# A rebuilt opening, last batch and tail in a fused cross-attention and expert-routing kernel

## What was changed

- Opening: the setup block is gone. Constants come in one packed transfer from the host, weights are laid out per partition ahead of the launch, x is loaded in 4 KB rows. Each engine does its part of the setup inside the main block: LN1 of batch 0 and its turns come first, then the weight halves (two operations for each half instead of 4 or 16), with waits at the first use of each. The bias row (bv Wo + bo) is computed by TensorE in batch 0 at step 6.
- Last batch: LN2 writes to the free tile `pr` and so doesn't wait for the store of x2; the second pair of turns goes to the free bank TP[1] and is copied by VectorE; the logits of three of the four batches are computed at step 8 in bank S[1], those of the last at step 15.
- Expert stage: w1 of an expert comes as one transfer of 4 MB, in 32 KB rows for each partition; the rows of merged are turned in a matching stride. Picked rows return in the drain of attention; outs in one transfer of 16 KB rows instead of four of 2 KB rows; the tanh of both gates is computed in the opening.
- The result is stored in 4 KB rows instead of 2 KB.

```diff
@@ -95,31 +99,33 @@
 
         slot = PER * n + i
         if i < KC:
-            src = w1[e, P * i:P * i + P, :]
+            src = w1[e, 0:D, :].rearrange("(p s) n -> s p n", p=P)[i]
         else:
             c = i - KC
             src = w2[e, D * c:D * c + D, :].rearrange("(p s) n -> p (s n)", p=P)
         sp.dma_start(self.ring[:, slot, :], src).then_inc(self.piece_in[slot], 16)
 
 
+    def load_w1(self, sp, w1, e, n):
+
+        sp.dma_start(self.ring[:, PER * n:PER * n + KC, :].rearrange("p s n -> p (s n)"),
+                     w1[e, 0:D, :].rearrange("(p s) n -> p (s n)", p=P)).then_inc(self.piece_in[PER * n], 16)
+
+
...
+        x2_end = pr[:].rearrange("p a c t -> p (a c t)").rearrange("p (t n) -> p t n", t=TT)
...
+            sp.dma_start(pack[:], consts).then_inc(pack_in, 16)
+            load(xt, x[0], x_in)
+            sp.dma_start(raw[0], wq).then_inc(load_w[0], 16)
+            load(ct, ctx[0], c_in)
+            sp.dma_start(raw[1], wk).then_inc(load_w[1], 16)
+            sp.dma_start(raw[2], wv).then_inc(load_w[2], 16)
+            sp.dma_start(bo_row, bo.rearrange("(a n) -> a n", a=1)).then_inc(bo_in, 16)
+            sp.dma_start(raw[3], wo).then_inc(load_w[3], 16)
+            sp.wait_ge(xT_mm, 2)
+            load(xt, x[1], x_in)
...
+            sp.wait_ge(p_out, 16 * (NG - 1))
+            sp.dma_start(sh.pk[:, 0:NG - 1, :], picked_dram[:, 0:NG - 1, :]).then_inc(sh.p_in, 16)
             sp.wait_ge(x2_out, 16 * B)
             sp.wait_ge(o_mm, 2 * B)
             pieces_to(6, 7, 12)
             sp.wait_ge(p_out, 16 * NG)
             pieces_to(13)
+            sp.dma_start(sh.pk[:, NG - 1, :], picked_dram[:, NG - 1, :]).then_inc(sh.p_in, 16)
...
+            def high_weights(i):
+
+                act.wait_ge(load_w[i], 16)
+                for k in (0, KH):
+                    act.activation(weights[i][:, 0, k:k + KH, :], raw[i][:, k:k + KH, :], ACT.Copy,
+                                   scale=SCALE if i == 0 else 1.0).then_inc(split_hi, 1)
+
+            act.wait_ge(pack_in, 16)
+            act.activation(sh.tanh[:], pack[:, PACK - 2:PACK], ACT.Tanh).then_inc(tanh_out, 1)
+            act.activation(q_bias[:], pack[:, 0:HB], ACT.Copy, scale=SCALE).then_inc(tanh_out, 1)
+            act.preload_act_table_set("natural_log_exp_and_others")
+            act.wait_ge(const, 3)
+            norm_guess(0, n1_mom, n1_guess, ln1)
+            for i in range(4):
+                high_weights(i)
+            act.wait_ge(tanh_out, 2)
             run_batches(act, step)
...
+                        if b < B:
+                            after(dve, x2_out, 16 * b)
+                            norm_apply(b - 1, x2[:, q, :, :], ln2, n2_step, n2_out)
+                        else:
+                            after(dve, turned, H * B)
+                            norm_apply(b - 1, x2[:, q, :, :], ln2, n2_step, n2_out, x2_end)
...
+                    if s == 14 and b == B:
+                        after(dve, x2T_mm, 2 * B)
+                        after(dve, m_out, 16 * (NG - 1))
+                        nc.vector.tensor_copy(x2T[GB - 1][:, 2:4, :].rearrange("p a t -> p (a t)"),
+                                              TP[1][:, :]).then_inc(x2T_out, 1)
...
+            def low_weights(n):
+
+                for k in (0, KH):
+                    dve.wait_ge(split_hi, 2 * n + 1 + k // KH)
+                    nc.vector.scalar_tensor_tensor(weights[n][:, 1, k:k + KH, :], raw[n][:, k:k + KH, :],
+                                                   SCALE if n == 0 else 1.0, weights[n][:, 0, k:k + KH, :], ALU.mult,
+                                                   ALU.subtract).then_inc(split_lo, 1)
+
+            dve.wait_ge(x_in, 16)
+            for t in range(TT):
+                norm_sums(0, t, xt, ln1, n1_sum, n1_mom)
+            norm_step(0, ln1, n1_guess, n1_step)
+            norm_apply(0, xt, ln1, n1_step, n1_out)
+            both_halves(0, 0, xT, xT_mm, xT_hi, xT_lo)
+            both_halves(0, 1, xT, xT_mm, xT_hi, xT_lo)
+            for n in range(3):
+                low_weights(n)
+            dve.wait_ge(tanh_out, 2)
+            step(-1, -1, 3)
+            low_weights(3)
+            dve.wait_ge(pack_in, 16)
+            for kk in range(KC):
+                last = nc.vector.tensor_copy(bv_wide[:, kk, :], bv_col[:, kk:kk + 1].broadcast_to([P, P]))
+            last.then_inc(setup_v, 1)
+            for b in range(0, B + 2):
+                step(b, b // GB, b % GB)
...
+            def turn_tiles(src, i, done, bank=M):
 
                 for c in range(2):
                     for t in range(TT):
-                        last = turn(M[:, T * c + P * t:T * c + P * t + P], src[:, t, P * (2 * i + c):P * (2 * i + c) + P],
+                        last = turn(bank[:, T * c + P * t:T * c + P * t + P], src[:, t, P * (2 * i + c):P * (2 * i + c) + P],
                                     ident[:])
                 last.then_inc(done, 1)
...
+            def logits(bank, batches):
+
+                for c in range(KC):
+                    for qq in batches:
+                        last = mm(bank[E * qq:E * qq + E, 0:T], gwT[:, c, :], x2T[qq][:, c, :], start=(c == 0),
+                                  stop=(c == KC - 1), skip_group_check=True)
+                return last
...
                             for kk in range(GB):
-                                last = mm(M[E * kk:E * kk + E, :], pickedT[:, t, E * kk:E * kk + E], x2[:, kk, t, :],
+                                last = mm(M[E * kk:E * kk + E, :], pickedT[:, t, E * kk:E * kk + E],
+                                          x2_end[:, t, :] if b == B + 1 and kk == GB - 1 else x2[:, kk, t, :],
                                           start=(t == 0), stop=(t == TT - 1), skip_group_check=True)
                         last.then_inc(r_m, 1)
                     if s == 5 and routing:
                         after(pe, r_mout, g)
                         for c in range(KC):
-                            last = turn(M[:, P * c:P * c + P], merged[:, P * c:P * c + P], ident[:])
+                            last = turn(M[:, P * c:P * c + P], merged[:, c:D:KC], ident[:])
                         last.then_inc(r_mt, 1)
                     if s == 9 and attn:
                         after(pe, o_scale, 2 * b)
...
-                        turn_tiles(x2[:, q, :, :], 1, x2T_mm)
+                        if b < B:
+                            after(pe, x2T_out, 2 * (b - 1) + 1)
+                            turn_tiles(x2[:, q, :, :], 1, x2T_mm)
+                        else:
+                            after(pe, pT_act, 8 * B)
+                            after(pe, pT_dve, 8 * B)
+                            turn_tiles(x2_end, 1, x2T_mm, TP[1])
+                    if s == 8 and b == B:
+                        after(pe, x2T_out, 2 * (B - 1))
+                        after(pe, expd, H * B)
+                        logits(S[1], range(GB - 1))
                     if s == 15 and fin and k == 0:
                         after(pe, x2T_out, 2 * b)
-                        for c in range(KC):
-                            for qq in range(GB):
-                                last = mm(M[E * qq:E * qq + E, 0:T], gwT[:, c, :], x2T[qq][:, c, :], start=(c == 0),
-                                          stop=(c == KC - 1), skip_group_check=True)
+                        last = logits(M if b < B else S[1], range(GB) if b < B else (GB - 1,))
                         last.then_inc(lg_mm, 1)
 
 
+                    if b == 0 and s == 6:
+                        pe.wait_ge(q_lo, 4)
+                        pe.wait_ge(setup_v, 1)
+                        pe.wait_ge(bo_in, 16)
+                        pe.wait_ge(load_w[3], 16)
+                        pe.wait_ge(const, 4)
+                        for kk in range(KC):
+                            mm(A[0][:, :], bv_wide[:, kk, :], raw[3][:, kk, :], start=(kk == 0), stop=False)
+                        mm(A[0][:, :], ones[:], bo_row, start=False, stop=True).then_inc(setup_mm, 1)
+
+
                     i, half = s // 2 % 2, s % 2
+                    if b == -1 and s in (0, 8, 12):
+                        pe.wait_ge(split_lo, 2 + 2 * (0, 8, 12).index(s))
+                    if b == 1 and s == 4:
+                        pe.wait_ge(split_lo, 4 * 2)
+                    if b == 0 and s == 8:
+                        pe.wait_ge(bias_out, 1)
                     if s < 4 and prep:
                         if half == 0:
                             after(pe, v_out, 2 * b + i + 1)
@@ -886,11 +914,16 @@
                         after(pe, xT_lo, most(2 * (b + 3), 2 * B))
                         if end:
                             after(pe, o_scale, most(2 * b + 1, 2 * B))
-                        turn_tiles(x2[:, q, :, :], 0, x2T_mm)
+                        turn_tiles(x2[:, q, :, :] if b < B else x2_end, 0, x2T_mm)
+            pe.wait_ge(const, 2)
+            pe.wait_ge(n1_out, 2)
```

(136 more changed lines are left out.)

30 lines of the change are left out of this document (9 added, 21 removed).

## The program it belongs to

```python
# B=32 batches, T=256 tokens, D=512, 16 heads of 32; E=32 experts, hidden 2048, top 8 tokens for each expert
def attn(q, k, v, Wq, bq, Wk, bk, Wv, bv, Wo, bo):
    qh, kh, vh = split_heads(q @ Wq + bq), split_heads(k @ Wk + bk), split_heads(v @ Wv + bv)
    p = softmax(einsum('bhqd,bhkd->bhqk', qh, kh) / sqrt(32))
    return merge_heads(einsum('bhqk,bhkd->bhqd', p, vh)) @ Wo + bo

def ffn(x, gate_w, gate_b, w1, w2):
    probs = softmax(einsum('bsd,ed->bse', x, gate_w) + gate_b, axis=-2)     # over the tokens
    vals, idx = top_k(probs, 8)                                           # for each expert
    merged = einsum('bked,bke->bed', take(x, idx), vals)
    h = gelu(einsum('bei,eih->beh', concat([merged, 1]), w1))             # w1 [32, 513, 2048]
    o = einsum('bej,ejo->beo', concat([h, 1]), w2)                        # w2 [32, 2049, 512]
    return zeros_like(x).at[idx].add(einsum('beo,bke->bkeo', o, vals))

x = x + tanh(g_xattn) * attn(layernorm(x), ctx, ctx, Wq, bq, Wk, bk, Wv, bv, Wo, bo)
y = x + tanh(g_ffn) * ffn(layernorm(x), gate_w, gate_b, w1, w2)
```

## Where the time went without the edit

| what | value |
|---|---|
| median of three executions | 2160.96 us |
| the profiled execution's own time | 2160.68 us, span 2158.8 us |
| busy: PE, DVE, ACT, POOL | 1829.2 (85%), 1237.4 (57%), 963.4 (45%), 159.2 us (7%) |
| DMA packets | 126202, of them under 512 B 25693, under 8 KB 90942; 519.96 MB |
| transfers of ring slots | 256 of 1024 KB, 26.3 us from issue to landing |
| expert stage, chain of waits | landings of ring slots 40.0 us apart for a pair of experts, 1.99 us for an issue on SyncE's queue |
| logits of the last group of four (PE L851, x32) | started in fours within 0.02 us of each other, one set each 0.43 us |
| load of a 512 KB tile of x (xt) | 3.8 us from issue to landing |
| expert stage, slices of the page | 422 GB/s, DMA engines over 9 tenths busy |

### Its profile

How to read it: one execution, slowest core, us unless ns; L and a number is a source line. 1 busy time by engine, 2 the same in 40 slices (tenths; PEclk the granted TensorE clock), 3 DMA queues, 4 the chain that set the end, 5 groups by cost and what they waited for, 6 DMA issues and landing times. The chain is left out here.

```text
span 2158.8 us, 38896 instructions
## 1 busy us (share of the span) xinstructions
PE 1829.2 (85%) x13630; PEld 1312.6 (61%) x13630; DVE 1237.4 (57%) x2533; ACT 963.4 (45%) x3104; POOL 159.2 (7%) x204
## 2 busy tenths in 40 slices
PE   5999999999999999999999999968666667657663
PEld 4788888888878888888888887722111112112132
DVE  5688788888888878888888878631000000000044
ACT  3666666666667666666666666630000000000000
POOL 1001010010010011001001101100000000000000
PEclk7999999999999999999999999979788788788765
DMA  5655656565556556656655665769999999999999
GB/s 158 156 147 157 155 138 162 143 158 140 155 150 164 138 147 157 157 133 165 156 135 149 169 149 134 235 246 411 422 422 422 422 422 422 423 422 422 422 362 386
DMA packets 126202, 519.96 MB, mean 241 GB/s; under 512 B 25693, under 2 KB 25693, under 8 KB 90942
## 3 DMA queue, kind: packets, MB, share of 16 engines
q1 hardware_dynamic: 105222, 460.68, 65.7%
q0 software_dynamic: 12112, 40.38, 5.3%
q10 hardware_dynamic: 8704, 16.78, 2.0%
HBM read 344.99 MB, written 38.40 MB: 178 GB/s over the span
## 5 line engine op out<-in xcount | busy, mean ns | idle before, releaser
L457 ACT ACTIVATE pr<-S,negmax 128x256 f32<-128x256 f32 x1024 | 476.7, 472 | 448.8 <-DVE negmax L641 440.3
L641 DVE TENSOR_REDUCE negmax<-S 128x2 f32<-128x512 f32 x512 | 350.7, 685 | 187.3 <-PE S L776 183.7
L1054 PE MATMUL OP<-ring,hT 128*32 128x512 f32 x1024 | 180.0, 867 | 159.4 <-DMA ring<-L_ffn_w_in 156.2
L786 PE MATMUL TP<-ident,pr 128*128 128x128 f32 x2048 | 308.1, 273 | 0.9 <-ACT pr L457 0.7
L786 PEld LDWEIGHTS TP<-ident,pr 128*128 128x128 f32 x2048 | 236.9, 140 | 2.1 <-issue 1.1
L979 ACT ACTIVATE o<-FP 32x512 f32<-32x512 f32 x32 | 18.8, 586 | 457.4 <-PE FP L1061 457.4
L1009 DVE COPY part<-OP 128x512 f32<-128x512 f32 x32 | 22.1, 691 | 348.3 <-PE OP L1057 348.3
L737 PE MATMUL A<-xT,w_q 128*128 128x256 f32 x1536 | 217.7, 292 | 1.5 <-DVE xT L594 1.5
L776 PE MATMUL S<-k_stack,q_stack 128*128 128x256 f32 x1024 | 210.7, 287 | 9.5 <-DMA k_stack<-qk 3.5
L737 PE MATMUL A<-cT,w_k 128*128 128x256 f32 x1536 | 215.6, 290 | 3.0 <-DVE cT L586 3.0
L746 PE MATMUL A<-w_o,oT 128*128 128x512 f32 x768 | 210.4, 409 | 0.7 <-DVE oT L632 0.6
(11 more groups left out here) (128 smaller groups left out, 2222.4 us busy)
## 6 DMA issues: line engine op xcount, KB each, us to landing
ring<-L_ffn_w_in SPq DMA_DIRECT2D x256, 1024.0 KB, 26.3
q_stack<-qk SPq DMA_DIRECT2D x512, 128.0 KB, 2.3
k_stack<-qk SPq DMA_DIRECT2D x512, 128.0 KB, 2.4
xt<-x_in SPq DMA_DIRECT2D x32, 512.0 KB, 3.8
ct<-ctx_in SPq DMA_DIRECT2D x32, 512.0 KB, 3.9
x<-x_in POOLq DMA_DIRECT2D x32, 512.0 KB, 4.9
x_scratch<-x POOLq DMA_DIRECT2D x32, 512.0 KB, 3.0
xr<-x_scratch SPq DMA_DIRECT2D x16, 1024.0 KB, 35.5
```

Source lines behind the costliest of these rows:

```text
L457: last = nc.scalar.activation(pr[:, s % 2, q, :], S[s % 2][:, T * q:T * q + T], ACT.Exp, bias=negmax[:, s % 2, q:q + 1], accum_out=den[:, ...
L641: nc.vector.reduce_max(negmax[:, s % 2, :], S[s % 2][:, :].rearrange("p (q t) -> p q t", q=TT), axis=AX.X, negate=True).then_inc(maxed, 1)
L786: last = turn(TP[hh % 2][:, T * kt + P * qt:T * kt + P * qt + P], pr[:, hh % 2, qt, P * kt:P * kt + P], ident[:])
L1054: last = mm(OP[n][B * c:B * c + B, :], hT[:, n, s, B * c:B * c + B], ring[:, PER * n + KC + c, D * s:D * s + D], start=(s == 0), stop=(s = ...
```

## Expected

The prediction took attention to be bound by TensorE and the expert stage by transfers at 422 GB/s; opening 11, last batch 4 and tail 6 sum to 21 us saved, so 2160 becomes 2139 us, range 2127 to 2149.

## Timing with the edit

About level: a run takes 0.44% more time than it did.

The changed kernel takes 2170.53 us (median of six executions, 2166.52 to 2172.93) against 2161.41 us for the kernel before: a ratio of 1.0044, with a 95% interval of 1.0029 to 1.006. It is 9 us slower, where 2139 us was forecast.

What follows compares the result with a forecast made beforehand.

Steps and rivals of the forecast that it cites:

- The forecast's term for the tail: End of the expert stage: outs in 16 KB rows and results in 4 KB rows give back about 6 us together.
- The opening: Start of the kernel: first projection near 17 us, 15 us earlier; net 11 us after the bias row's cost.
- The matmuls of the bias row: Batch 0, where TensorE is the bound: 6 us at the low clock, no longer hidden, cost 3 to 6 us.
- The last batch: End of attention: no 2.06 us wait for x2's store, turns and overlapped copy about 2 us; sum 4 us.
- taking three of them early: Last batch's logits: computing three batches' early brings nothing, since one batch alone takes as long as four.
- The strongest way to slower: Expert stage: 4 MB w1 transfer breaks the stream, 2 us for each of 15 pairs, giving 2169 us; slower 0.03.
- The sum: Whole kernel: opening 11, last batch 4 and tail 6 save 21 us, so 2160 becomes 2139 us.

## Afterwards

### Why the prediction was wrong

**The main cause.** The change was forecast to save 21 us and cost 9. Nearly all that it does saves about as much as forecast, or more; one line of it costs more than all of that. It is the line that reads outs, the experts' 2 MB of results, back from DRAM before they are combined: one transfer in place of four. With this return alone put back to four transfers the kernel took 2132.05 us, 26 us less than the kernel before (2157.87 us). With the one transfer alone put into the kernel before (and the rows of the last two experts behind it) it took 2199.7 us, 42 us more. In the changed kernel it costs the difference of the two ratios to before, 1.0044 - 0.9884 = 0.016 of 2160 us, or 35 us.

**The mechanism.** The transfer moves 128 rows of 16 KB, but its DRAM side is written as `e (k g) n -> k e (g n)`: the slowest dimension is k, of size 4. The packet records show four of its packets under way at once, for 37 of 51 us, where the four transfers before had 15. Everything else in the tail hangs on it: the rows of the last two experts and then every combining matmul wait for outs, from 2050 to 2098 us no compute engine has work, and the results can't be stored. Four engines are only part of the 51 us. At the 0.62 us that such a packet took in the fastest layout, 32 packets on each of four engines would be through in about 20 us (an estimate); here a packet took 1.40 us. The x rows that the other engines bring in meanwhile are slowed too, to 0.82 us for a packet that takes 0.31 elsewhere, and the rate falls to 163 to 204 GB/s. Why the packets are slowed so stays open. With the scratch laid out so that source and destination both have 128 as their slowest dimension, the same single transfer of the same 2 MB in the same 16 KB rows goes up to 16 packets at a time, is through in 7 us instead of 51, and the kernel takes 2125.23 us. The spacing of the rows in DRAM isn't the reason by itself, as the four transfers of the 2132.05 us kernel read rows 64 KB apart too.

The Trainium skill, page "DMA: Bandwidth & Descriptors", section "Why a DMA increments its semaphore by 16 and not by 1", says that a transfer runs on the largest number of engines up to 16 that divides the slowest dimension of both sides. By that rule, 4 and 128 give 4 engines, 30 and 30 give 15, and 32 or 128 on both sides give 16; the counts of packets at once here are 4, 15 and 16, so the traces agree.

**The step that failed.** The forecast's term for the tail said that outs in 16 KB rows, together with results in 4 KB rows, give back about 6 us: the 279 GB/s between 2060 and 2080 us was put down to outs returning in 2 KB pieces. That was never so, and the change did not alter the size of these rows. The packet records of the kernel before have outs in 120 packets of 16 KB already, since the eight rows of a group lie next to each other on both sides. What that window did hold was these packets, from 2062.2 to 2075.8 us, at 1.22 us each: half the rate of the 32 KB packets of w1 in the changed kernel (1.22 us too). With contiguous sources and the four transfers kept, the packets still took 1.29 us and the kernel 2134.84 us, so the DRAM side is not the reason; with one transfer to all 128 partitions on 16 engines they took 0.62 us. Whether the 32 partitions of each of the four transfers make the difference, or the splitting itself, was not separated. So one transfer was the right aim, worth 7 to 10 us by the medians (2125.23 against 2132.05 and 2134.84) and 7.1 and 8.3 us in the traces from the first refill of the weight ring to the end; the order of its dimensions undid it. Instead of a gain of some us the return cost 35. The forecast priced the size of the rows and never asked how many engines take part. What the results in 4 KB rows gave by themselves was not measured. The Trainium skill, page "SBUF — State Buffer", section "Door 1: The DMA port swizzle", says that 32 neighbouring partitions reach only 8 of the 16 ports through which transfers enter SBUF; packets at half rate in the four transfers agree with that, but the 1.40 us of the transfer on four engines, which writes 128 partitions in all, were not taken apart.

**The opening: right in time, too dear in its cost.** The first projection was forecast at 17 us and came at 17.10, 14.8 us earlier than before. The matmuls of the bias row (bv Wo + bo), now in batch 0, were to cost 3 to 6 us. Those on the weights took 3.70 us there, against 5.97 in the opening before. The forecast put the 5.97 down to the low clock, which the profile doesn't show: its granted clock is 1.00 both there (9 to 15 us, with no record before 13.7) and at the new place. The lead over the kernel before is 16.4 us at the last batch's residual, larger than at the first projection. No net cost is to be seen; the row's own price was not measured by itself.

**The last batch: about right.** 4 us were forecast, from LN2 no longer waiting for the store of x2 and from turns that follow each other. The lead grows from 16.4 to 19.6 us between the residual and the logits, 3.2 us. The logits of one batch alone took 3.62 us where four took as long, so taking three of them early indeed brought nothing. Then 2.3 us are lost again between attention and the experts: ScalarE waits 4.5 us there instead of 2.2. What it waits for stays open.

**The strongest way to slower: the wrong culprit.** The forecast named w1 in one 4 MB transfer, at 2 us more for each pair of experts, 2169 us in all. The measured time, 2170.53 us, lies close to that by accident. The pair of experts became shorter, 39.6 instead of 40.0 us (the matmuls on w2 that the chain of waits runs through start at 1523.48 and 1563.05 us). With w1 put back to 1 MB pieces (and outs in four transfers) the kernel took 2138.85 us, 6.8 us more than with the large transfer. The forecast's sum had nothing for this gain.

**The sum.** At the first refill of the ring 17.0 us were gained, where 15 had been forecast. From there to the end the kernel before took 702.4 us and the one with outs in four transfers 692.9, 9.5 less, of which w1 in one transfer is some 6. That makes 26.5, against 26 measured for that kernel. With the one transfer of outs this stretch took 729.5 us: 36.6 more, which takes the whole gain and some 10 us besides.

### What to carry to other kernels

Before merging transfers into one, look at the slowest dimension on both sides: here 4 against 128 kept four packets under way, 30 against 30 fifteen, and 32 or 128 on both sides sixteen. One view such as `k e (g n)` with k = 4 turned 15 or 16 engines into 4 without a change in bytes or rows. If necessary lay the scratch out in the order in which it is read back, so that both sides have 128 rows in one dimension. A DMA share near 1 with GB/s far below the rest of the stage (here 1.02 at 204 GB/s) is no proof of small packets: ask how large the packets are, how many are under way at once and how long each takes, above all for a transfer that everything behind it waits for.

### What the runs showed of the hardware

- A transfer with 4 as its slowest dimension in DRAM and 128 rows of 16 KB held four packets at once and took 51 us for 2 MB; with 128 on both sides it held up to 16 and took 7 us.
- Packets of 16 KB took 1.22 to 1.29 us in transfers to 30 or 32 partitions, from contiguous and from spaced rows of DRAM alike. In one transfer to 128 partitions they took 0.62 us on 16 engines, and 1.40 to 1.56 us on four.
- While four engines were at such rows, packets of 8 KB on the others took up to 0.82 us in the changed kernel instead of 0.31 (medians of 10 us). Whether the ways into SBUF or something else is the cause wasn't tried.
- Weights whose w1 half came in rows of 32 KB moved at 422 to 433 GB/s, all in rows of 8 KB at 422: 6.8 us over the 120 MB of w1 that come in this way. A packet of 32 KB took 1.22 us, one of 8 KB 0.31.
